# One run over slots for both halves of the columns, or one run per half

## The diff under test

The open columns of the two halves are handled apart. The plan sorts the tokens of a partition twice, once by the open count of each half, and computes class bounds for each half. `tropical_slots` is called twice, first for half 0, then for half 1, each with its own semaphores and buffers. A slot now selects and merges columns of one half alone: class g merges g columns, with classes 16, 8, 6, 4, 3 and 2, so that a group of up to four columns may hold fewer. On GpSimd, three copies of row numbers and the waits that follow them become one copy of three numbers (`now`), and the gather of open values moves behind the gather of `t`. The slots for `tropical_general` are the two lists of the densest slots, one behind the other.

```diff
-CLASSES = (8, 4, 3, 2, 1)
+CLASSES = (16, 8, 6, 4, 3, 2)
...
-        tropical_slots(nc, v, left_dram, t_dram)
+        for k in range(KD):
+            tropical_slots(nc, v, k, left_dram, t_dram)
...
-            then(dve.tensor_reduce(fewest[:, :], done_count[:, :].rearrange("p (s k) -> p s k", k=KD), AX.X, ALU.min))
-            then(dve.tensor_scalar(fewest[:, :], fewest[:, :], -2.0 * P, 2.0 * P * P, ALU.mult, ALU.add))
-            then(dve.tensor_tensor(key[:, :], fewest[:, :], order[:, 0:TILES], ALU.add))
+            then(dve.tensor_scalar(key[:, :, :], done_count[:, :].rearrange("p (s k) -> p k s", k=KD),
+                                   -2.0 * P, 2.0 * P * P, ALU.mult, ALU.add))
+            for k in range(KD):
+                last = dve.tensor_tensor(key[:, k, :], key[:, k, :], v["tile_no"][:, 0:TILES], ALU.add)
+            then(last)
...
             for r in range(TILES // 8):
                 eight = slice(8 * r, 8 * r + 8)
-                then(dve.max(sorted_key[:, eight], src[:, :]))
-                then(dve.match_replace(left_key[:, :], sorted_key[:, eight], src[:, :], -1.0))
+                for k in range(KD):
+                    last = dve.max(sorted_key[:, k, eight], src[:, k, :])
+                then(last)
+                for k in range(KD):
+                    last = dve.match_replace(left_key[:, k, :], sorted_key[:, k, eight], src[:, k, :], -1.0)
+                then(last)
                 src = left_key
...
-            def slot_pair(i, g, base):
+            def slot_pair(i, g, first, hot):
                 for j in range(2):
                     s = i + j

-                    held(2, selected, s + 2)
-                    y_gather(s + 3, 1 - j, s + 4)
-
-                    held(3, fetched_used, RING + GRP * (s * g + base) + 1)
-                    t_gather(s + 2, j, s + 3)
-                    pool.tensor_copy(t_to[j][:, :], to_all[:, ds(s, 1)]).then_inc(to_named, 1)
-
-                    held(4, fetched_used, RING + GRP * (s * g + base) + GRP * g)
-                    held(5, to_named, s + 1)
-                    pool.indirect_dma_start(t_dram, bass.IndirectOffsetOnAxis(t_to[j][:, 0:1], 0), t_out[j][:, :], None)\
+                    held(0, fetched_used, RING + first + j * g + 1)
+                    pool.tensor_copy(now[j][:, :], rows[:, ds(s + 3, 1), :].rearrange("p o n -> p (o n)"))\
+                        .then_inc(now_named, 1)
+                    held(1, now_named, s + 1)
+                    t_gather(j, now[j][:, 1:2])
+                    y_gather(1 - j, now[j][:, 0:1])
+
+                    held(2, fetched_used, RING + first + j * g + g)
+                    pool.indirect_dma_start(t_dram, bass.IndirectOffsetOnAxis(now[j][:, 2:3], 0), t_out[j][:, :], None)\
                         .then_inc(t_kept[j], 16)
...
-                for k in range(KD):
-                    last = dve.max(top[j][:, k, 0:CAND], y[j][:, k, :])
-                last.then_inc(select_steps, 1)
+                last = dve.max(top[j][:, 0:CAND], y[j][:, :]).then_inc(select_steps, 1)
                 held(1, select_steps, s * STEPS + 1)
-                for k in range(KD):
-                    last = dve.max_index(place[:, k, 0:CAND], top[j][:, k, 0:CAND], y[j][:, k, :])
+                last = dve.max_index(place[:, 0:CAND], top[j][:, 0:CAND], y[j][:, :])
...
-            def slot_pair(i, g, base):
-                first = i * g + base
+            def slot_pair(i, g, first, hot):
                 for j in range(2):
-                    dve.wait_ge(fetched_used, (first + j * g) * GRP + RING)
-                    select(i + j + 1, 1 - j, (i + 2 * j) * 8 + 16, 2 if g > CAND // 2 else 1)
-                    for c in range(g * GRP):
-                        use(first, i + j, j, g, j * g * GRP + c, (i + 2) * 8)
+                    dve.wait_ge(fetched_used, first + j * g + RING)
+                    select(i + j + 1, 1 - j, (i + 2 * j) * 8 + 16, 2 if g > CAND else 1)
+                    for c in range(g):
+                        use(first, j, g, c, (i + 2) * 8)
```

More of the change, by code:

```diff
@@ L1309, in stage_tropical @@
             done_count=sb("t_donecount", [P, 2 * TILES]),
-            order=sb("t_order", [P, SLOTS]),
-            from_all=sb("t_fromall", [P, SLOTS], I32), to_all=sb("t_toall", [P, SLOTS], I32),
-            bounds=sb("t_bounds", [1, 16], I32),
+            tile_no=sb("t_tileno", [P, SLOTS]),
+            rows=[sb(f"t_rows{k}", [P, SLOTS, 3], I32) for k in range(KD)],
+            dense_from=sb("t_densefrom", [P, 2 * SLOTS], I32), dense_to=sb("t_denseto", [P, 2 * SLOTS], I32),
+            bounds=[sb(f"t_bounds{k}", [1, 3 * len(CLASSES) - 2], I32) for k in range(KD)],
+            dense_slots=sb("t_denseslots", [1, 2], I32),
         )
@@ L1361, in _ @@
             sp.dma_start(v["p_plus"][:, :], a["p_plus"]).then_inc(const_in, 16)
-            sp.dma_start(v["order"][:, :], a["tile_no"].to_broadcast([P, SLOTS])).then_inc(const_in, 16)
+            sp.dma_start(v["tile_no"][:, :], a["tile_no"].to_broadcast([P, SLOTS])).then_inc(const_in, 16)
             sp.wait_ge(wmax_col_ready, KD)
@@ L1831, in tropical_plan @@
         K = len(CLASSES)
[L1832 to L1842, removed]
+        C = KD * (K + 1)
+        GROUPS = [-(-g // GRP) for g in CLASSES]
+        key, left_key, sorted_key = (sb(n, [P, KD, TILES]) for n in ("key", "leftkey", "sortedkey"))
+        above = sb("above", [P, C, TILES])
+        whole, is_open = sb("whole", [P, KD, TILES]), sb("isopen", [P, KD, TILES])
+        order, row, from_row, no_token, no_token2 = (
+            sb(n, [P, KD, SLOTS]) for n in ("order", "row", "fromrow", "notoken", "notoken2"))
+        count, most = sb("count", [P, C]), sb("most", [C, 1])
+        even = sb("even", [1, K + 1, KD])
+        flat = sb("flat", [1, 3 * K - 2, KD])
+        dense = sb("dense", [1, 2])
+        ps_count = ctx.enter_context(nc.psum_tensor("tp_pscount", [C, P], F32))
+        ps_most = ctx.enter_context(nc.psum_tensor("tp_psmost", [1, C], F32))
+        done_count, rows, ident = (v[n] for n in ("done_count", "rows", "ident"))
+        counted, count_turned, most_ready, most_turned = (
+            sem(n) for n in ("counted", "count_turned", "most_ready", "most_turned"))
         steps = Steps(sem("steps"), 1)
@@ L1847, in _ @@
         def _(pe):
[L1848 to L1851, removed]
+            pe.wait_ge(counted, 1)
+            pe.transpose(ps_count[:, :], count[:, :], ident[:, :]).then_inc(count_turned, 1)
+            pe.wait_ge(most_ready, 1)
+            pe.transpose(ps_most[:, :], most[:, :], ident[0:C, 0:C]).then_inc(most_turned, 1)
         @block.vector
@@ L1859, in _ @@
             steps.begin(0)
-            then(dve.tensor_reduce(fewest[:, :], done_count[:, :].rearrange("p (s k) -> p s k", k=KD), AX.X, ALU.min))
-            then(dve.tensor_scalar(fewest[:, :], fewest[:, :], -2.0 * P, 2.0 * P * P, ALU.mult, ALU.add))
-            then(dve.tensor_tensor(key[:, :], fewest[:, :], order[:, 0:TILES], ALU.add))
[L1864 to L1868, removed]
+            then(dve.tensor_scalar(key[:, :, :], done_count[:, :].rearrange("p (s k) -> p k s", k=KD),
[3 more added lines that the diff above has]
+            then(last)
+            for c, g in enumerate(CLASSES[1:] + (0, CLASSES[0])):
+                last = dve.tensor_scalar(above[:, KD * c:KD * c + KD, :], key[:, :, :], 2.0 * P * (g + 1), None, ALU.is_ge)
+            then(last)
+            dve.tensor_reduce(count[:, :], above[:, :, :], AX.X, ALU.add).then_inc(counted, 1)
             src = key
@@ L1880, in _ @@
[L1880 to L1886, removed]
@@ L1893, in _ @@
[L1893 to L1900, removed]
@@ L1901, in _ @@
[L1901 to L1907, removed]
@@ new lines, in _ @@
+                then(last)
+                src = left_key
+                if r == 0:
+                    dve.wait_ge(count_turned, 1)
+                    dve.tensor_reduce(most[:, :], ps_count[:, :], AX.X, ALU.max).then_inc(most_ready, 1)
+            then(dve.tensor_scalar(whole[:, :, :], sorted_key[:, :, :], 0.5 / P, -0.25, ALU.mult, ALU.add))
+            then(dve.tensor_scalar(whole[:, :, :], whole[:, :, :], ROUND, None, ALU.add))
+            then(dve.tensor_scalar(whole[:, :, :], whole[:, :, :], ROUND, None, ALU.subtract))
@@ new lines, in _ @@
+            dve.tensor_scalar(is_open[:, :, :], sorted_key[:, :, :], 2.0 * P, None, ALU.is_ge)
+            then(dve.scalar_tensor_tensor(whole[:, :, :], whole[:, :, :], -2.0 * P, sorted_key[:, :, :], ALU.mult, ALU.add))
+            then(dve.memset(order[:, :, TILES:SLOTS], 0.0))
+            then(dve.tensor_tensor(order[:, :, 0:TILES], whole[:, :, :], is_open[:, :, :], ALU.mult))
+            dve.tensor_scalar(row[:, :, :], order[:, :, :], -1.0, float(P), ALU.add, ALU.mult)
+            for r in range(2):
+                dve.tensor_scalar(no_token2[:, :, :].rearrange("p k (s r) -> p (k s) r", r=2)[:, :, r],
```

(159 more changed lines are left out.)

61 lines of the change are left out of this document (20 added, 41 removed).

## What the kernel has to compute

```python
def blk_fn(xx):
    t = jnp.max(xx[:, None, :] + Wt[None, :, :], axis=-1) + bt      # tokens x 1024, maximum over 256 columns
    z = t[:, :, None]
    cvx = jnp.max(z * sl_cvx[None] + of_cvx[None], axis=-1)
    ccv = jnp.min(z * sl_ccv[None] + of_ccv[None], axis=-1)
    return s * cvx + (1.0 - s) * ccv
trop = jax.lax.map(blk_fn, xb).reshape(T, FFN)
```

## Baseline

| what | us |
| --- | --- |
| time, median of 3 runs (7197.23 to 7199.57) | 7198.53 |
| the profiled execution's own time | 7195.66 |
| its span | 7193.9 |
| `tropical_plan` on VectorE, from its first to its last instruction | 4301.4 to 4323.0 |
| first merge of `tropical_slots` | 4340.6 |
| last store issued by `tropical_slots` | 5560.0 |

### One profiled run, no edit

One profiled execution on the slowest core, in us unless ns is written; L12 is line 12 of the kernel. 1 busy time (PEld: TensorE's weight loads), 2 busy tenths in 40 slices (PEclk: granted clock), 3 DMA queues, 4 the chain that ended last, 5 costly groups with the idle time before them and its releaser, 6 DMA issues. The chain is left out here.

```text
span 7193.9 us, 107569 instructions
## 1 busy us (share of the span) xinstructions
PE 6380.4 (89%) x31084; PEld 4414.3 (61%) x31084; DVE 5517.3 (77%) x9823; ACT 3380.7 (47%) x6149; POOL 1740.0 (24%) x3907
## 2 busy tenths in 40 slices
PE   9989999999888836888888877888877799999999
PEld 6659999999877734555555554555444344444444
DVE  8983333333488886888888888999998799999998
ACT  6652222222244414555555552222211577777786
POOL 3320000000044414555555541122356000000000
PEclk9999999999899978999999998999999899999999
DMA  4430000000154422111111111012244222222211
GB/s 137 136 119 1 0 0 0 0 0 0 43 154 152 154 89 81 66 65 65 65 65 65 65 62 32 33 62 75 96 152 163 91 74 76 78 80 76 80 66 59
DMA packets 355974, 517.50 MB, mean 72 GB/s; under 512 B 27392, under 2 KB 297344, under 8 KB 355840
## 3 DMA queue, kind: packets, MB, share of 16 engines
q1 hardware_dynamic: 322944, 400.58, 17.2%
q0 software_dynamic: 32896, 115.51, 4.8%
HBM read 294.20 MB, written 221.79 MB: 72 GB/s over the span
## 5 line engine op out<-in xcount | busy, mean ns | idle before, releaser
L1788 DVE SCALAR_TENSOR_TENSOR t_tout<-t_fetched,t_top,t_tout 128x1024 f32<-128x1024 f32 x896 | 1145.1, 1278 | 242.6 <-PE t_fetched L1703 232.5
L1703 PE MATMUL t_fetched<-t_wpart,t_onehot 128*128 128x512 f32 x4096 | 1181.6, 416 | 160.2 <-DVE t_tout L1788 143.1
L2055 PE MATMUL ts_fetched<-t_wpart,ts_onehot 128*128 128x512 f32 x3232 | 991.6, 434 | 162.3 <-DVE ts_tout L2131 106.8
L1703 PEld LDWEIGHTS t_fetched<-t_wpart,t_onehot 128*128 128x128 f32 x4096 | 700.8, 188 | 513.9 <-DVE t_tout L1788 341.6
L580 PEld LDWEIGHTS l_ps<-hx,l_whh 128*128 128x128 f32 x8192 | 962.8, 193 | 16.8 <-DVE hx L521 3.7
L580 PE MATMUL l_ps<-hx,l_whh 128*128 (+1 forms) x8192 | 950.8, 275 | 3.2 <-DVE hx L521 3.2
L2131 DVE SCALAR_TENSOR_TENSOR ts_tout<-ts_fetched,ts_top,ts_tout 128x1024 f32<-128x1024 f32 x716 | 919.2, 1284 | 26.8 <-PE ts_fetched L2055 0.6
L2055 PEld LDWEIGHTS ts_fetched<-t_wpart,ts_onehot 128*128 128x128 f32 x3232 | 576.0, 197 | 494.7 <-DVE ts_tout L2131 388.3
L545 ACT ACTIVATE l_act<-l_ps 128x128 f32<-128x128 f32 x1024 | 284.1, 278 | 1054.2 <-PE l_ps L580 1054.2
L2559 DVE SCALAR_TENSOR_TENSOR f_line<-f_hinge,f_vec,f_line 128x1024 f32<-128x1024 f32 x512 | 656.8, 1283 | 63.0 <-ACT f_hinge L2443 48.9
L2027 ACT ACTIVATE ts_dist<-ts_index,t_pminus 128x512 f32<-128x512 f32 x202 | 139.3, 690 | 978.1 <-PE ts_index L2045 943.9
(11 more groups left out here) (370 smaller groups left out, 10723.1 us busy)
## 6 DMA issues: line engine op xcount, KB each, us to landing
t<-t_tout SPq DMA_DIRECT2D x128, 512.0 KB, 2.6
f_t<-t SPq DMA_DIRECT2D x64, 1024.0 KB, 5.2
g_adj<-in_adj SPq DMA_DIRECT2D x128, 256.0 KB, 3.0
g_adjt<-in_adjt SPq DMA_DIRECT2D x128, 256.0 KB, 2.7
t_x<-x_normalised SPq DMA_DIRECT2D x130, 128.0 KB, 2.3
g_x<-in_x SPq DMA_DIRECT2D x64, 256.0 KB, 2.8
x_kept<-g_x SPq DMA_DIRECT2D x64, 256.0 KB, 2.2
g_x<-x_kept SPq DMA_DIRECT2D x64, 256.0 KB, 2.8
```

Of the source, the lines that this page charges most:

```text
L1703: mm = pe.matmul(fetched[c % RING][:, h * CH:(h + 1) * CH], one_hot[g][:, c % GRP * P:(c % GRP + 1) * P], w_part[part][:, k, h * CH:(h + 1 ...
L1788: dve.scalar_tensor_tensor(t_out[j][:, :], column[:, :], value, t_out[j][:, :], ALU.add, ALU.max)\
L2055: mm = pe.matmul(fetched[buf][:, h * CH:(h + 1) * CH], one_hot[b][:, c % GRP * P:(c % GRP + 1) * P], w_part[part][:, k, h * CH:(h + 1) * C ...
```

## Forecast, written ahead of the run

VectorE was taken to pace the slots, with GpSimd pacing the 80 smallest after the change. Fewer columns (-220 us), selecting (+25), GpSimd (+68), second start (+28) and sorting (+12) gave -87 us: 7112 us, between 7035 and 7195.

## Measured

Run time went down by 3.5%.

The changed kernel takes 6949.93 us (median of 4 runs, 6945.72 to 6952.28) against 7199.0 us, a ratio of 0.9654 with a 95% interval of 0.9637 to 0.967. The profiled execution has a span of 6949.7 us.

A forecast was written before the change was run, and what follows sets the result against it.

The forecast's parts named there:

- the count of columns: Slot merges on VectorE: open columns spread over both halves by chance, so 320 per half, 640 instead of 808.
- columns merged: VectorE's merges over slots: 168 fewer at 1.31 us each, 220 us less.
- time beside the merges: Slots, 156 for 92: selecting adds 25 us on VectorE, GpSimd's pace in the 80 smallest adds 68 us.
- second start and drain: Second run over slots: 17 us before its first merge and 11 us after its last, 28 us more.
- second sorted order in the plan: Plan before the slots: sorting tokens a second time adds about 12 us.
- slots of two columns: Smallest slots: VectorE needs 3.75 us, but GpSimd's three transfers, copy and waits take about 4.6 us and set the pace.
- The way to a slower time: Slot runs: halves' open counts go together, stores return late; 115 us saved, 180 added, 7264 us; slower by over 0.2%: 0.18.

## Review

### Why the prediction named the right cause and missed its size

**The main cause.** The kernel became 249 us faster because VectorE makes 540 merges, each of one column of the weights for 128 tokens, instead of 808: with an order of its own (tokens sorted by the half's own count of open columns, those that may still raise the result), each half of the columns merges only what it needs itself. At 1.31 us from merge to merge, 268 columns fewer are 351 us. Put back to a common order for both halves, with everything else as changed, the kernel merges 796 columns and takes 7353 us, slower than the 7195 us of before. So the two orders alone are worth 403 us; the rest of the change without them loses 158 us.

**The step that failed** is the count of columns: "the slot counts of the classes fall off as if a token's open columns were spread over both halves by chance", and so 320 columns in each half, 640 in all. (A slot is 128 tokens handled together; its class says how many columns are merged for them.) Measured were 366 and 174, 540 in all. The terms beside the measurements:

| term | forecast, us | measured, us |
| --- | --- | --- |
| columns merged (640 forecast, 540 measured) | -220 | -351 |
| time beside the merges, for more slots (156 forecast, 132 measured) | +93 | +63 |
| second start and drain | +28 | +31 |
| second sorted order in the plan | +12 | +13 |
| sum | -87 | -244 |

(The sum measured is that of the profiled executions. The time beside the merges is the time from a run's first to its last merge less 1.31 us a column: 160 us over 92 slots before, 224 us over 132 after. The second start is 27.8 us between the two runs over slots, one per half, and 3.0 us more at the two ends.)

The 131 us in the first line are most of the miss. The halves are not alike: the first 128 columns of the weights need 366 merges in 82 slots, the last 128 only 174 in 50. So the fuller half needed 46 more than forecast and the emptier one 146 less. The second line is 30 us better only because there were fewer slots: a slot cost 1.70 us beside its merges (224 us over 132), where the forecast had put 1.54 (240 us over 156). In the kernel before, the slots were counted by the fuller half of each token. These counts could not tell whether two like halves took turns at being the fuller one, or one half nearly always was. I took the first, and the second is nearer: the 92 common slots of before are only 10 more than the first half needs alone. The emptier half had been carried through all of them. Why the first half holds more open columns was not measured.

**What did not hold of the first explanation.** I then expected that halves less unlike would bring the forecast 640 columns. With even and odd columns as halves they were 318 and 206, 524 in all, and 6904 us. So the sum with two orders is nearly the same for both splits (540 and 524). What differed between the splits is the cost of a common order: 796 columns for the first and last 128, 732 for even and odd (7244 us). Neither split gives like halves, so what those would need was not measured, and the forecast's 640 remain untested.

**What held.** A merge kept its 1284 ns. The second start and the second order in the plan cost what was forecast, 31 us for 28 and 13 us for 12. VectorE gives the pace up to GpSimd in slots of two columns: they take 4.35 us as a rule and 4.73 on the mean, for 4.6 forecast, where merging and selecting would need an estimated 3.75. With GpSimd's old loop put back (three copies of row numbers with their waits, the gather of open values first), these slots take 5.13 us as a rule and the kernel 34 us more. The new loop with its one copy, put alone into the kernel before, is worth nothing (7195.2 against 7194.8 us): GpSimd there waited for merges anyway, 809 us in all instead of 707.

**The way to a slower time** that was named needed some 85 slots in each half and short slots of well over 4.6 us. One half came near that with 82 slots, but the other had 50, and the short slots took 4.73 us on the mean.

### What to carry to other kernels

Work that is padded to the larger of two needs hides the smaller one. Before splitting it, count each side by itself, since counts by the larger side do not tell what the smaller one needs: here 540 columns came where an assumption of like sides gave 640. An engine that only waits can carry extra work at no cost until the pacing engine's part shrinks; the same lighter loop on GpSimd was worth nothing before the split and 34 us after it.

### What the runs showed of the hardware beside this

TensorE's clock fell in the short slots. Each line has the length of a stretch, the busy time (and number of instructions) of TensorE, its weight loads, VectorE, ScalarE and GpSimd, then TensorE's granted clock, the busy share of the DMA engines and their GB/s. First come the slots of two columns after (two stretches), then the smallest class before:

```profile
4800.00:4976.00 176.00, 111.48 (x360) 71.30 (x360) 124.19 (x290) 31.74 (x72) 134.24 (x262) 0.78 0.68 236
5181.00:5320.00 139.00, 88.50 (x280) 55.74 (x280) 97.30 (x226) 24.86 (x56) 106.06 (x206) 0.73 0.68 236
```

```profile
5265.00:5560.00 295.00, 221.68 (x852) 132.15 (x852) 276.79 (x558) 55.46 (x84) 193.26 (x517) 0.95 0.51 172
```

TensorE was granted 0.78 and 0.73 of its full clock there, for 0.95 before. In the first of these stretches it stood idle 73.7 us for one-hot matrices. In the stretch of the kernel before it waited for none of them, but 96.4 us for merges. The eight matmuls of a slot take 2.38 us where the granted clock is 1.00 (4826 to 4835 us), and 3.25 to 3.78 us in slots a few us earlier, in a stretch at 0.72 (4808 to 4820 us). From 4795 us up to these slower ones TensorE was never idle for more than 1.45 us at a time. In one stretch (4856 to 4862 us) the mean is 0.50, the lower level of 1.2 GHz.

Of the 66 steps from one slot of two columns to the next, 8 took over 6 us instead of 4.35. In the one that ends with the store at 4829 us VectorE waited 3.37 us for TensorE, which had waited 2.93 us for ScalarE's one-hot matrix. With even and odd columns as halves 2 of 62 steps were that long, and with GpSimd's old loop 2 of 66, although the granted clock there was 0.73 (4800 to 4994 us). So at a pace of 5.13 us a slot a low clock alone did not bring these waits. What starts them was not tried, and stays open.
